# Layer 3 of a graph stack: z of two light tiles scaled ahead of the coefficients, and two result tiles of the last product begun early

## What was changed

ScalarE scales `ZB` for the first two light tiles before it takes the exponentials of the coefficients, and VectorE clamps both before it works on the coefficients. The last product uses banks 6, 7 and 0. TensorE begins result tiles 0 and 1 with 13 of the 15 source tiles (all but 8 and 9) before it multiplies the last source tile, and finishes them with the two that are missing after the last split. For this ScalarE casts column tile 1 ahead of the last four exponentials, and GpSimd may begin its casts when 11 source tiles have been multiplied. `begun_part` is new, and the branch `over_all3`, which these inputs do not take, gets its own cast of tile 1.

```diff
@@ -78,7 +78,7 @@
 FOUND_SECOND = 12
 FOUND_THIRD = 15
 NONE = -3.0e4
-WIDE = (None, (0, 1, 2), (1, 6, 0), (0, 1, 2))
+WIDE = (None, (0, 1, 2), (1, 6, 0), (6, 7, 0))
 EPS = 1e-5
 TINY = 1.2e-38
 KB = 1024
@@ -726,7 +726,7 @@
                     nc.gpsimd.indirect_dma_start(AT[:, t, :], None, at_rows[:, :],
                                                  bass.IndirectOffsetOnAxis(ap=idx[:, t:t + 1], axis=0)
                                                  ).then_inc(at_gathered[t % 2], 16)
-                pool.wait_ge(u3_bank, ET - 2)
+                pool.wait_ge(u3_bank, ET - 4)
 
             choose(pool, 3, by_lists, over_all3)
             for b in range(2):
@@ -878,7 +878,7 @@
 
             def wide_products(dst, number, turned=None, projected=None):
 
-                for t in (1, 3):
+                for t in (1, 3) if number != 3 else (3,):
                     if number != 1 or t == 3:
                         odd_tile(t, T * number + (0 if number != 2 else t - 3))
                 for q in range(NG):
@@ -970,6 +970,7 @@
                 for q in range(4):
                     act.wait_ge(u_turned, q + 1)
                     nc.scalar.copy(Un[:, 4 * q:4 * q + 4, :].rearrange("p t f -> p (t f)"), bank[q][:, :]).then_inc(un_ready, 1)
+                odd_tile(1, 3 * T)
 
             def coefficients():
 
@@ -1018,9 +1019,9 @@
                     piece(n, c)
 
             def by_lists():
-                coefficients()
                 scaled(0)
                 scaled(1)
+                coefficients()
                 exponential(0)
                 line(2, 2)
                 line(2, 3)
@@ -1054,6 +1055,9 @@
                 for n in range(9, ET):
                     logarithm(n)
                     exponential(n - 1)
+                for b in range(2):
+                    act.wait_ge(at_gathered[b], 16 * ((ET + 1 - b) // 2))
+                odd_tile(1, 3 * T)
                 exponential(ET - 1)
 
             choose(act, 3, by_lists, over_all3)
@@ -1449,6 +1453,13 @@
                         last.then_inc(u_turned, 1)
                 wide_rest(pcs3, 3, 0)
 
+            def begun_part(t, first, end):
+
+                for kt in range(first, end):
+                    last = nc.tensor.matmul(bank[WIDE[3][t % 3]][:, 0:2 * D], Ar[t % 4][:, kt, :], pcs3[:, kt, :],
+                                            start=kt == 0, stop=kt == ALONE - 1)
+                return last
+
             def turn_bank(n, c):
 
                 if n > 0:
@@ -1479,9 +1490,20 @@
                         turn_bank(n, c)
                         if n > 0:
                             u_part(n - 1, c)
+                held = ORDER[-2]
+                pe.wait_ge(u3_split, ET - 2)
+                for t in range(2):
+                    tile_waits(3, t)
+                    for first, end in ((0, held), (ALONE, ET)):
+                        begun_part(t, first, end)
                 for c in range(4):
                     u_part(ET - 1, c)
-                wide_rest(pcs3, 3, 0, tiles=ET)
+                pe.wait_ge(pieces_ready, NG * 3 + NG)
+                for t in range(2):
+                    begun_part(t, held, ALONE).then_inc(mm_bank, 1)
+                for t in range(2, T):
+                    tile_waits(3, t)
+                    wide_part(pcs3, 3, t, 0, ET, ET).then_inc(mm_bank, 1)
 
             choose(pe, 3, by_lists, over_all3)
 
@@ -2132,8 +2154,8 @@
             def by_lists():
 
                 clamped(0)
+                clamped(1)
                 coefficients()
-                clamped(1)
                 sums(2)
                 for n in range(2, ET):
                     if n >= 3:
```

## The program it belongs to

```python
h = jnp.maximum(_layernorm(x, axis=-1), 0.0)
x = x + _L3_gnn_ref(h, adj, L3_gnn_W, L3_gnn_a)

def _L3_gnn_ref(X, A, W, a):
    XW = jnp.matmul(X, W)
    s_col = jnp.matmul(XW, a[0, :f])
    s_row = jnp.matmul(XW, a[0, f:])
    Z1 = jax.nn.leaky_relu(s_row[:, None] + s_col[None, :], negative_slope=0.01)
    den = jnp.exp(Z1)
    num = jnp.matmul(A, den)
    att = jnp.where(num != 0, den / jnp.where(num != 0, num, 1.0), 0.0)
    H = jnp.matmul(A, jnp.matmul(att, XW))
    return H
```

## Where the time went without the edit

| | |
|---|---|
| time, median of 3 runs | 542.88 us (542.65 to 543.41) |
| the profiled execution | 544.14 us, span 542.3 us |
| granted TensorE clock, mean | 0.879 |
| busy: PE, DVE, ACT, POOL | 420.6, 416.4, 252.2, 111.8 us |
| chain that ended last, by engine | PE 48%, DVE 38%, ACT 5%, issue 4% |

### Profiler output for the unedited kernel

The page is one execution under the profiler, slowest core; times in us unless marked ns, Lnnn a source line. Parts: engine busy times, 40 slices in busy tenths (PEclk is TensorE's granted clock), DMA queues, the critical chain, the costliest instruction groups (busy, mean ns, idle before and its releaser), DMA issues.

```text
span 542.3 us, 10314 instructions
## 1 busy us (share of the span) xinstructions
PE 420.6 (78%) x4073; PEld 384.0 (71%) x4073; DVE 416.4 (77%) x881; ACT 252.2 (47%) x343; POOL 111.8 (21%) x110
## 2 busy tenths in 40 slices
PE   0796617799898989979979989862609776889996
PEld 0696617799898986535569988842609766778996
DVE  2869987889999996976889558647999979996122
ACT  1899700111111141213546565443878757565563
POOL 2106800000101000010216435214640000001251
PEclk9996556799899987979989989985858887999999
DMA  7999003333333300000000300006551000000011
GB/s 274 387 343 341 21 7 118 117 117 118 118 116 102 131 0 1 1 1 1 1 2 1 133 1 1 0 2 197 171 177 42 1 0 1 0 1 1 1 40 39
DMA packets 13028, 42.42 MB, mean 78 GB/s; under 512 B 1263, under 2 KB 4271, under 8 KB 10799
## 3 DMA queue, kind: packets, MB, share of 16 engines
q1 hardware_dynamic: 9839, 33.28, 17.1%
q0 software_dynamic: 2160, 7.87, 4.8%
q10 hardware_dynamic: 976, 0.59, 0.4%
HBM read 32.24 MB, written 9.48 MB: 77 GB/s over the span
## 4 chain that ended last, share of the span: by engine, by line
PE 48%; DVE 38%; ACT 5%; issue 4%; POOL 2%; DMA 2%; DVEq 0%; ACTq 0%; POOLq 0%; SPq 0%
PE bank L1282 13%; PE bank L1203 9%; DVE near L1657 6%; PE bank L1467 5%; PE bank L1222 5%; PE bank L1457 4%; DVE Fl L2119 4%; DVE Fl L2109 3%; DVE Fl L2112 3%; PE bank L1205 3%; PE bank L1238 2%; DVE stats L1522 2%; DMA X<-in_x 2%; DVE Fl L2105 2%; DVE zc L1787 1%
## 5 line engine op out<-in xcount | busy, mean ns | idle before, releaser
L1282 PE MATMUL bank<-pcs,Ar 128*128 128x256 f32 x752 | 95.4, 289 | 7.4 <-DVEq L1554 4.1
L1282 PEld LDWEIGHTS bank<-pcs,Ar 128*128 128x128 f32 x752 | 92.9, 196 | 9.2 <-DVEq L1554 4.5
L1203 PE MATMUL bank<-whp,G 128*128 128x136 bf16 x768 | 68.6, 236 | 11.8 <-DVE G L1773 11.8
L649 POOL CAST Ar<-AT 128x2048 fp32r<-128x2048 bf16 x24 | 46.4, 1945 | 151.6 <-PE bank L1467 93.7
L1457 PE MATMUL bank<-ident,Fl 128*128 128x128 f32 x240 | 41.1, 302 | 46.5 <-DVE Fl L2119 35.5
L1203 PEld LDWEIGHTS bank<-whp,G 128*128 128x128 bf16 x768 | 60.0, 106 | 12.5 <-issue 7.9
L1467 PE MATMUL bank<-XW,aT 128*128 128x128 f32 x480 | 67.6, 289 | 0.0
L1457 PEld LDWEIGHTS bank<-ident,Fl 128*128 128x128 f32 x240 | 31.7, 157 | 48.7 <-DVE Fl L2119 37.3
L1467 PEld LDWEIGHTS bank<-XW,aT 128*128 128x128 f32 x480 | 63.1, 206 | 0.0
L1787 DVE SCALAR_TENSOR_TENSOR zc<-rows,wc,ATc 128x128 f32<-128x128 f32 (+1 forms) x192 | 53.6, 349 | 9.1 <-ACT wc L824 5.6
L1205 PE MATMUL bank<-AT,G 128*128 (+1 forms) x256 | 59.1, 231 | 0.0
(11 more groups left out here) (259 smaller groups left out, 722.0 us busy)
## 6 DMA issues: line engine op xcount, KB each, us to landing
a<-in_adj SPq DMA_DIRECT2D x16, 1024.0 KB, 5.9
at_rows<-AT SPq DMA_DIRECT2D x16, 512.0 KB, 4.5
rows<-tau SPq DMA_DIRECT2D x16, 256.0 KB, 3.5
OH<-lo_rows SPq DMA_DIRECT2D x1, 1728.0 KB, 6.5
out<-X SPq DMA_DIRECT2D x4, 256.0 KB, 2.2
AT<-at_rows,idx POOLq DMA_INDIRECT x15, 5.1
W<-in_L_gnn_W ACTq DMA_DIRECT2D x1, 192.0 KB, 6.2
attB<-in_L_gnn_att_weight ACTq DMA_DIRECT2D x1, 128.0 KB, 5.2
```

Source lines behind the costliest of these rows:

```text
L649: nc.gpsimd.tensor_copy(Ar[t % 4][:, :, :], AT[:, :, t * P:t * P + P]).then_inc(ar_even, 1)
L1203: nc.tensor.matmul(bank[b % 2][:, WC * c:WC * c + WC], G[b % 2][:, jt, :], whp[:, jt, k, :], start=jt == first and k == 0, stop=jt == end ...
L1282: last = nc.tensor.matmul(bank[WIDE[number][t % 3]][:, 0:2 * D], Ar[t % 4][:, kt, :], pieces[:, kt, :], start=kt == 0, stop=kt == tiles - 1)
```

## On the chip

Change in run time: +0.96%.

| | before | changed |
|---|---|---|
| time, median | 542.66 us (9 runs) | 547.62 us (9 runs, 545.5 to 551.24) |
| ratio | | 1.0096, 95% interval 1.0067 to 1.0124 |
| profiled execution | 544.14 us, span 542.3 us | 548.74 us, span 546.8 us |
| granted TensorE clock, mean | 0.879 | 0.875 |

The change makes the kernel slower by about 1.0%, some 5 us. Lines of the changed kernel: L2118 is the clamp (L2096 before), L2127, L2134 and L2141 are VectorE's long operations of a heavy tile (L2105, L2112, L2119 before), L1468 the turns (L1457) and L1478 the products (L1467), L1459 the begun matmuls.

What follows compares the result with a forecast made beforehand. VectorE sets the pace from the first light tile to the exponents of the last tile but one, TensorE from 493.15 to the end; -2.4 + 3.0 + 1.2 = +1.8 us, so 544.7 us, range 542.6 to 546.0.

Steps and rivals of the forecast that it cites:

- the removed wait: Before the first clamp: VectorE's wait of 2.40 us for ScalarE goes, and the chain behind starts earlier, -2.4 us.
- The casts hold VectorE: Behind the 11th multiplied tile, about 485: GpSimd's two casts hold VectorE by 2.8 to 3.6 us, +3.0 us.
- The low clock behind the longer wait: Behind TensorE's wait before 493.15, grown from 1.26 to about 4 us: slower turns and products, +1.2 us.
- The begun tiles save nothing: At the last product: begun matmuls only change places, TensorE's wait of 0.99 us for the last split stays.

## Review

### Why the prediction was wrong

The main cause of the measured outcome: GpSimd's two casts, let go two source tiles earlier, ran into the stretch where VectorE sets the pace. They held VectorE by 2.2 us, and TensorE's longer wait then cost 1.6 us at the lower clock. With the casts alone made early in the kernel before, the time rose to 546.6 us (ratio 1.0066, 1.0042 to 1.0090); with the casts alone put back in the changed kernel it fell from 547.6 to 543.5 us (ratio to the kernel before 1.0015, 0.9989 to 1.0040).

The forecast was slower, by 1.8 us to 544.7 us, range 542.6 to 546.0. The measured 547.6 us lies outside. The direction and this cause were foreseen. Two steps of the sum failed: the removed wait was counted as a full gain, and the low clock behind the earlier start was counted at nothing. Point by point:

- **The removed wait, forecast -2.4 us: wrong in size, -0.9 us.** The step took all of VectorE's wait of 2.40 us before the first clamp as gain. Two things stood behind it. VectorE's branch into this part of the program, some 0.9 us, had run under ScalarE's work, and now it is the wait (0.96 us are left; that it had been hidden is read from the chains of waits, no run took the branch out). And the second clamp, moved ahead of the coefficients, keeps ScalarE's first line waiting: with that clamp alone put back, the way from VectorE's last small operation to the first maximum fell from 9.47 to 8.94 us; before the change it was 10.38.
- **The low clock in the three stretches after the start: missing from the sum, +1.4 us.** The forecast shifted everything behind the first clamp as one block. But TensorE waits about 18, 4 and 4 us before three stretches of turns and products (turns transpose a bank, products multiply by `XW`), and part of each then runs at the lower level of the clock (granted clock 0.50 in the first 5.4 us of the first stretch of the changed kernel). How much was not the same in the two orders. These stretches took 30.6 us with the old order, in two traces, and 31.9 to 32.0 us with ScalarE's new order, in four traces of four kernels; the profiled changed kernel had 32.8 us. With TensorE kept busy by dummy transposes in those waits, the granted clock was 1.00 and the changed kernel with its casts put back went from 543.5 to 539.9 us (ratio to the kernel before 0.9938, 0.9903 to 0.9972, instead of 1.0015, 0.9989 to 1.0040). So the new start as a whole gives nothing that the runs show: alone it measured a ratio of 0.9996 (0.9970 to 1.0021), and its trace is 0.4 us longer. Why the low clock costs more with the new order stays open.
- **The casts hold VectorE, forecast +3.0 us: right in kind, 2.2 us in size.** The `sums` operation took 2.03 instead of 1.35 us and the next 3.87 instead of 2.35 us: 0.68 + 1.52 = 2.20. The estimate of 2.8 to 3.6 us for two casts went by an operation of layer 2 that took 2.41 us beside a cast (0.69 without one), a hold of 1.7 us, and allowed too little for the splits beside the first. Here the operation that ran when the casts were released kept its 2.34 us and ended at 486.90. VectorE's splits, whose large input is in PSUM, then took their usual 0.34 and 0.35 us beside the first cast, and the `sums` operation began its record at 487.70 and lost 0.68 us. So the first cast kept VectorE out from 486.90 to about 488.4, 1.5 us (an estimate from these rows), of which 0.68 were felt, and the second cast cost 1.52 us. The Trainium skill, page "SBUF — State Buffer", section "SBUF: two separate sides", says that GpSimd and a VectorE operation that needs the shared pair of ports exclude each other for a whole instruction, and that the one that starts first has it. The trace agrees: the two casts, released while a VectorE operation ran, took 5.46 us in the record instead of 3.73, and the two long VectorE operations then stretched in turn.
- **The low clock behind the longer wait, counted as +1.2 us: it came, +1.6 us.** TensorE waited 3.46 instead of 1.26 us (about 4 were forecast), and the next two turns and two products took 0.99, 1.71, 0.85 and 0.97 us instead of 0.66, 0.89, 0.44 and 0.89. With 24 dummy transposes in that wait they took 0.66, 0.89, 0.44 and 0.89 us, and from the wait's end to the end of the kernel the trace was 1.63 us shorter; the times alone, a ratio of 1.0071 (1.0035 to 1.0107) against 1.0096 (1.0067 to 1.0124), do not separate the two. The Trainium skill, page "TensorE: Matmul & The Clock Gate", section "What's actually happening", has two levels of the clock, set by how busy TensorE has been; the trace agrees: the granted clock was 0.62 on average over the slow stretch and 1.00 with the wait filled.
- **The begun tiles save nothing: right.** TensorE had no gap for them. The 26 matmuls took 3.11 us ahead of the last source tile's products, the wait for the last split stayed at 0.99 us, and the trace of the changed kernel with its casts put back, which has the begun tiles, is 0.04 us from that of the kernel with only the new start (167.47 and 167.43 us from VectorE's last small operation before the branch to the end).

Together: -0.91 + 1.4 + 2.20 + 1.6 = +4.3 us from parts that repeat. The medians differ by 5.0 us, 3.6 to 6.7 by the interval of the ratio; what the 0.7 us between 4.3 and 5.0 are is not shown. The profiled execution had 0.8 to 0.9 us more at the low clock. Of the 2.5 us by which the forecast fell short of the 4.3, 1.5 are the oversized gain and 1.4 the missing clock term; the casts and the clock behind them, forecast at 4.2 and measured at 3.8, take 0.4 back.

### What to carry to other kernels

A wait that is removed gives back only down to what stood hidden under it: look at what else the engine does in that time (here a branch) and at what the new order puts ahead of the next link. GpSimd's casts were free here where VectorE idled, and cost 2.2 us where it set the pace; before such a release is moved earlier, look at VectorE's operations under the new place, and ask whether anybody wants the result sooner, which nobody did here. Where TensorE waited before a critical stretch, here 3.46 to 18 us, moving the stretch was not neutral: count the low clock, or keep TensorE busy in the wait.

### What the runs showed of the hardware

- A cast on GpSimd and a long VectorE operation took turns, each waiting inside its own record: 5.46 us for two casts that take 3.73 alone, 2.03 for 1.35 and 3.87 for 2.35 on VectorE.
- 150 dummy transposes in an 18 us wait and 28 in each of two 4 us waits went with a granted clock of 1.00 over the stretches behind them, and made the kernel 4.2 us faster than without them by the ratios, 3.6 us by the traces: more than any part of the change gave.
- The loss at the low clock repeated to 0.1 us between different kernels with the same order of ScalarE at the start (31.96, 31.91, 31.89 and 31.98 us over three stretches; 30.60 and 30.54 with the old order), yet one execution had 32.78.
